# A graph network's second norm on TensorE instead of VectorE, with unused products beside it

## The diff under test

For nodes and for the second edge pass the second norm becomes a product. With a = tanh(...) in rows, `(a - mean) * g1 * rstd + be1` is written as `rstd * (a @ ((I - 1/D) * g1) + std * be1)`: `w1z` holds that matrix and below it the row `be1`, and the rows get their `std` as a 97th column. The tile is transposed, copied to SBUF and multiplied as the two products before it are, and VectorE multiplies the product by `rstd` and adds the residual, which is loaded a second time from DRAM. Scaling by `g1` and the addition of `be1` on VectorE go. The products of a node tile now share bank 0 (first and second) and bank 1 (third). The chain is one step longer. The unused products: five a step in the first edge pass as before, four in the second (none before), two in all other steps with nodes (none before).

```diff
-END = NU + 6
+END = NU + 7
+        w1z = sb("w1z", [DA, D])
+            dve.scalar_tensor_tensor(out=w1z[0:D, :], in0=ident[0:D, 0:D], scalar=-1.0 / D, in1=g1b[0:D, :],
+                                     op0=ALU.add, op1=ALU.mult)
...
# SyncE
+            def load_residual(u):
+                if u.within(NU):
+                    if (u - R).exists:
+                        sp.wait_ge(node.s_o.sem, node.s_o.upto(u - R))
+                    sp.dma_start(node.x1[:, u.slot], node_rows(x, u)).then_inc(node.x1_in[u.slot], 16)
...
# ScalarE, the chain of nodes
-                if c is node and (t - 5).within(n):
-                    relu_x1(c, 0, G, t - 5, t)
+                if c is node and (t - 4).within(n):
+                    copy_ut(0, DA, c.s_tp3, c.s_ut3, t - 4, 4)
                 if t.within(n):
                     tanh(c.a1[:, t.slot, :, 0:D], k, c.rstd[0][:, w, 0:G], c.s_q1, c.s_a1, t)
+                if c is node and (t - 6).within(n):
+                    relu_x1(c, 0, G, t - 6, t)
...
# TensorE
+            def node_chain(t):
+                c, n, a1, a2 = node, NU, t - 2, t - 4
+                if t.within(n):
+                    turn(c.u[:, t.c % 2], 0, DA, c.s_tp1)
+                if a1.within(n):
+                    turn(c.a1[:, a1.slot, :, 0:DA], 1, DA, c.s_tp2)
+                if t.within(n):
+                    pe.wait_ge(c.s_ut1.sem, c.s_ut1.upto(t))
+                if a2.within(n):
+                    pe.wait_ge(c.s_a2_std.sem, c.s_a2_std.upto(a2))
+                    turn(c.a2[:, a2.slot], 0, DA, c.s_tp3)
+                if t.within(n):
+                    product(0, w0, c.s_q1)
+                if a2.within(n):
+                    pe.wait_ge(c.s_ut3.sem, c.s_ut3.upto(a2))
+                    product(1, w1z, c.s_q3, of=4)
+                if a1.within(n):
+                    pe.wait_ge(c.s_ut2.sem, c.s_ut2.upto(a1))
+                    if t.within(n):
+                        pe.wait_ge(c.s_a1.sem, c.s_a1.upto(t))
+                    product(0, w1n, c.s_q2, of=1)
...
-            def busy(s):
+            def busy(s, n):
                 if (s - 1).exists:
                     pe.wait_ge(node.s_ut1.sem, node.s_ut1.upto(s - 1))
-                for _ in range(5):
+                if (s - 5).exists:
+                    pe.wait_ge(node.s_ut3.sem, node.s_ut3.upto(s - 5))
+                for _ in range(n if s.number != 0 else 0):
                     pe.matmul(TPS[0][:, :], ident[0:DA, :], ut[0:DA, 0, :], start=True, stop=True)
             def step(s):
                 if (s - S1).within(EU):
-                    busy(s)
-                chain(node, 0, s, NU)
+                    busy(s, 5)
+                elif (s - S2).within(EU):
+                    busy(s, 4)
+                elif s.within(NU):
+                    busy(s, 2)
+                node_chain(s)
...
+                if k.within(EU + 1):                 # second edge pass, k = t - 2
+                    turn(e2.a2[:, k.slot, :, 0:DA], 3, DA, e2.s_tp3, mk)
...
+                    product(3, w1z, e2.s_q3, mk)
...
# VectorE, rstds: beside the series
                 for g in range(G):
-                    series(s, 1 + g)
-                    if beside:
-                        scaled(node, u, 1, G, w, g)
-                series(s, 5)
-                if (s - 2).within(NU):
-                    add_be1(node, s - 2)
+                    series(s, 2 + g)
+                    if rows:
+                        i = product_row(node, u, 1, 1, g)
+                    if held and g < G - 1:
+                        hold_link(k, G - 2 - g)
...
+            def product_row(c, u, q, b, g):
+                o = G if c is node else 0
+                return dve.scalar_tensor_tensor(out=c.x1[:, u.slot, g, :], in0=qv(q, g),
+                                                scalar=c.rstd[b][:, u.c % 2, o + g:o + g + 1], in1=c.x1[:, u.slot, g, :],
+                                                op0=ALU.mult, op1=ALU.add)
```

More of the change, by code:

```diff
@@ L63 @@
 S3 = S2 + EU + 7
-END = NU + 6
+END = NU + 7
 END3 = EU + 4
-STATS = NU + 5
+STATS = NU + 6
 LNS = 2 * (2 * G + 3 * G)
@@ L270, in __init__ @@
             def __init__(self, name, step0, columns, sets):
-                self.x = ring(name + "_x") if name != "e2" else edge.x
+                self.x = ring(name + "_x") if name != "e2" else None
                 self.u = ring(name + "_u", DA if name != "e2" else DZ, 2)
                 self.a1 = ring(name + "_a1", DZ) if name != "e2" else None
-                self.a2 = ring(name + "_a2", D) if name != "e2" else edge.a1[:, :, :, 0:D]
+                self.a2 = ring(name + "_a2", DA if name == "node" else D) if name != "e2" else edge.a1
                 self.x1 = ring(name + "_x1") if name != "e2" else edge.x1
@@ L283, in __init__ @@
                 self.nb = sb(name + "_nb", [P, 2, G])
-                self.z = sb(name + "_z", [P, G, D])
+                self.z = sb(name + "_z", [P, G, D]) if name == "edge" else None
                 self.loaded = (ring_sems(name + "_loaded") if name != "e2"
@@ L293, in __init__ @@
                 self.s_h = sem(name + "_h") if name != "e2" else s_rowin.again(1)
-                self.s_z = sem(name + "_z") if name != "e2" else s_cntin.again(1)
+                self.s_z = None if name == "node" else sem(name + "_z") if name != "e2" else s_cntin.again(1)
                 self.s_tp1, self.s_ut1, self.s_q1 = (sem(f"{name}_{k}") for k in ("tp1", "ut1", "q1"))
@@ L300, in __init__ @@
                     self.s_relu = sem(name + "_relu")
-                self.s_xb = sem(name + "_xb") if name != "e2" else s_falls.again(1)
+                self.s_xb = None if name == "node" else sem(name + "_xb") if name != "e2" else s_falls.again(1)
+                if name == "node":
+                    self.x1_in = ring_sems("node_x1_in")
+                    self.s_a2_std, self.s_tp3, self.s_ut3, self.s_q3 = (
+                        sem(f"node_{k}") for k in ("a2_std", "tp3", "ut3", "q3"))
+                if name == "e2":
+                    self.s_a2_std, self.s_tp3, self.s_ut3, self.s_q3 = (
+                        k.again(EU) for k in (edge.s_a1_std, edge.s_tp2, edge.s_ut2, edge.s_q2))
                 if name != "edge":
@@ L337, in build @@
         hd3, sums3 = xd, sums
-        eg3, ab3, ex3, ln3 = node.z, node.h[:, 0], edge.z, node.h[:, 1]
+        eg3, ab3, ex3, ln3 = edge.u[:, 0, :, 0:D], node.h[:, 0], edge.z, node.h[:, 1]
         firsts, masked, masked2 = (msg[:, :, :].rearrange("p g d -> p (g d)")[:, k * P:(k + 1) * P]
@@ L419, in build @@
         in3_loaded = hd_stored.again((0, EU + 1, 16))
-        sum3_stored = sum_stored.again((0, EU, 16))
+        sum3_stored = rows_in.again((0, EU, 16))
         s_ix3, s_ixput3 = s_ix1.again(EU), s_now.again(2 * SEARCH)
         s_tp3, s_ut3, s_q3 = (c.again(EU) for c in (edge.s_tp1, edge.s_ut1, edge.s_q1))
-        s_tanh3, s_abs3, s_ea3, s_ln3 = (c.again(EU) for c in (edge.s_a1, edge.s_ut2, edge.s_a2, edge.s_h))
+        s_tanh3, s_ea3, s_ln3 = (c.again(EU) for c in (edge.s_a1, edge.s_a2, edge.s_h))
+        s_abs3 = e2.s_ut3.again(EU + 1)
         s_m3, s_gt3 = s_msg.again(EU), edge.s_x1.again(EU)
@@ L550, in load2, with load_residual2 @@
                     sp.dma_start(zd2[:, u.slot, 0:n, :], edge_rows(z_dst, u)).then_inc(zd2_loaded[u.slot], 16)
+            def load_residual2(u):
+                if u.within(EU + 1):
+                    n = 1 if u.j is None and u.c == EU else G
                     if (u - R).exists:
-                        sp.wait_ge(e2.s_xb.sem, e2.s_xb.upto(u - R))
-                    sp.dma_start(e2.x[:, u.slot, 0:n, :], edge_rows(x_dst, u)).then_inc(e2.loaded[u.slot], 16)
+                        sp.wait_ge(e2.s_o.sem, e2.s_o.upto(u - R))
+                    sp.dma_start(e2.x1[:, u.slot, 0:n, :], edge_rows(x_dst, u)).then_inc(e2.loaded[u.slot], 16)
             def load_overlay(u):
@@ L868, in _, with copy_ut @@
         def _(act):
-            def copy_ut(k, n, before, ready, u):
+            def copy_ut(k, n, before, ready, u, to=None):
                 act.wait_ge(before.sem, before.upto(u))
-                nc.scalar.copy(ut[0:n, k, :], TPS[k][0:n, :]).then_inc(ready.sem, 1)
+                nc.scalar.copy(ut[0:n, k if to is None else to, :], TPS[k][0:n, :]).then_inc(ready.sem, 1)
             def tanh(to, k, scale, before, ready, u, n=G):
@@ L926, in chain @@
                     tanh(c.a1[:, t.slot, :, 0:D], k, c.rstd[0][:, w, 0:G], c.s_q1, c.s_a1, t)
+                if c is node and (t - 6).within(n):
+                    if (t - 8).exists:
+                        act.wait_ge(c.s_o.sem, c.s_o.upto(t - 8))
+                    relu_x1(c, 0, G, t - 6, t)
                 if (t - 2).within(n):
-                    if (t - 2 - R).exists:
+                    if c is edge and (t - 2 - R).exists:
                         act.wait_ge(c.s_x1.sem, c.s_x1.upto(t - 2 - R))
```

(110 more changed lines are left out.)

69 lines of the change are left out of this document (28 added, 41 removed).

## The program it belongs to

```python
h = relu(ln(x))
# two graph convolutions, each with self loops:
for W, b, g, be in ((W0, b0, g0, be0), (W1, b1, g1, be1)):
    h = segment_sum((h @ W)[src] * norm, dst) + b
    h = tanh(h)
    h = (h - mean(h)) * rsqrt(var(h) + 1e-5)
    h = h * g + be                      # the second time: "the second norm"
x = x + h
h = relu(ln(x))
x = x + gated_edge_layer(h, src, dst, edge_attr)   # sigmoid and softplus of two products
```

## The kernel as it stood

| what | value |
|---|---|
| median of 3 runs | 2698.74 us (2698.7 to 2704.01) |
| the profiled execution's own time | 2700.19 us |
| its span in the profile | 2698.4 us |
| busy: VectorE (DVE) | 2405.2 us, 89% |
| busy: ScalarE (ACT) | 1960.5 us, 73% |
| busy: TensorE (PE) | 1927.9 us, 71% |
| busy: GpSimd (POOL) | 1234.0 us, 46% |
| mean granted TensorE clock | 0.713 of full speed |

### Its profile

One profiled execution on the slowest core, in us unless ns is written; L12 is line 12 of the kernel. 1 busy time (PEld: TensorE's weight loads), 2 busy tenths in 40 slices (PEclk: granted clock), 3 DMA queues, 4 the chain that ended last, 5 costly groups with the idle time before them and its releaser, 6 DMA issues.

```text
span 2698.4 us, 49663 instructions
## 1 busy us (share of the span) xinstructions
PE 1927.9 (71%) x9351; PEld 1616.7 (60%) x9351; DVE 2405.2 (89%) x10909; ACT 1960.5 (73%) x6192; POOL 1234.0 (46%) x1489
## 2 busy tenths in 40 slices
PE   3777588877887777676666666666777777589895
PEld 2776456555555555565555555556666666477674
DVE  6999889999999999899999999998999999666664
ACT  2888578888888888766666666667777777477775
POOL 0000176666666664044434434422565562066665
PEclk9878689999999999555555555555555555598987
DMA  5222133343434343233333333332555553266663
GB/s 167 87 89 92 37 97 108 113 122 113 124 111 125 113 120 107 83 112 122 122 119 121 122 121 116 122 98 87 163 153 157 158 154 108 79 166 163 164 159 90
DMA packets 413091, 322.48 MB, mean 120 GB/s; under 512 B 270482, under 2 KB 400301, under 8 KB 412801
## 3 DMA queue, kind: packets, MB, share of 16 engines
q1 hardware_dynamic: 381365, 288.58, 35.0%
q0 software_dynamic: 31584, 32.51, 5.7%
HBM read 182.14 MB, written 161.66 MB: 127 GB/s over the span
## 4 chain that ended last, share of the span: by engine, by line
DVE 33%; ACT 28%; PE 27%; issue 9%; DMA 1%; SPq 1%; DVEq 0%; POOL 0%; ACTq 0%; POOLq 0%
PE q L1028 14%; DVE bn_all L1450 7%; PE tp L1023 7%; ACT node_a L877 5%; ACT node_u L898 4%; ACT node_h L884 3%; ACT ut L872 3%; PE tp L1115 3%; DVE sums L1609 3%; DVE node_x L1559 2%; ACT edge_h L884 2%; ACT edge_a L877 2%; DVE edge_x L1559 2%; DVE e_u L1795 2%; PE q L1162 2%
## 5 line engine op out<-in xcount | busy, mean ns | idle before, releaser
L1028 PE MATMUL q<-w,ut 97*128 97x96 f32 x2354 | 457.5, 356 | 169.5 <-ACT ut L872 130.3
L872 ACT COPY ut<-tp 97x512 f32<-97x512 f32 (+1 forms) x590 | 336.8, 598 | 292.9 <-PE tp L1023 291.6
L1028 PEld LDWEIGHTS q<-w,ut 97*128 97x128 f32 x2354 | 399.8, 257 | 224.2 <-ACT ut L872 177.9
L1023 PE MATMUL tp<-ident,node_u 128*97 128x128 f32 x784 | 188.8, 383 | 421.9 <-ACT node_u L898 299.2
L877 ACT ACTIVATE node_a<-q,rstd_all 128x96 f32<-128x96 f32 x1568 | 395.4, 347 | 94.9 <-PE q L1028 94.2
L1023 PEld LDWEIGHTS tp<-ident,node_u 128*97 128x97 f32 x784 | 140.5, 233 | 480.8 <-ACT node_u L898 341.8
L1028 PE MATMUL q<-w1n,ut 97*128 97x96 f32 x1960 | 373.3, 355 | 1.8 <-ACT ut L872 1.8
L1028 PEld LDWEIGHTS q<-w1n,ut 97*128 97x128 f32 x1960 | 352.4, 269 | 3.1 <-ACT ut L872 3.1
L671 POOL DMA_INDIRECT zs<-z_dst,ixr x196 | 255.2, 1302 | 136.5 <-DMA zs<-z_src 69.3
L884 ACT ACTIVATE node_h<-node_x,node_nb,rstd_all 128x96 f32<-128x96 f32 x784 | 303.6, 468 | 6.8 <-DVE node_nb L1509 6.8
L671 POOL DMA_INDIRECT edge_x<-in_x_dram,ixr x196 | 256.9, 1311 | 89.2 <-issue 68.2
(11 more groups left out here) (287 smaller groups left out, 4554.4 us busy)
## 6 DMA issues: line engine op xcount, KB each, us to landing
node_x<-in_x_dram SPq DMA_DIRECT2D x196, 192.0 KB
out_dram<-node_o SPq DMA_DIRECT2D x196, 192.0 KB, 2.0
sum_tab<-sums SPq DMA_DIRECT2D x98, 192.0 KB, 1.9
hs<-h_src SPq DMA_DIRECT2D x98, 192.0 KB, 3.2
xd<-src_rows SPq DMA_DIRECT2D x25, 512.0 KB, 3.5
z_src<-edge_a SPq DMA_DIRECT2D x49, 196.0 KB, 2.6
z_dst<-ad SPq DMA_DIRECT2D x49, 196.0 KB, 2.7
zs<-z_src SPq DMA_DIRECT2D x49, 196.0 KB, 2.5
```

Of the source, the lines that this page charges most:

```text
L872: nc.scalar.copy(ut[0:n, k, :], TPS[k][0:n, :]).then_inc(ready.sem, 1)
L1023: i = pe.transpose(TPS[k][0:n, g * P:(g + 1) * P], rows[:, g, :], ident[:, :])
L1028: i = pe.matmul(qv(k, g), ut[0:w.shape[0], k, g * P:(g + 1) * P], w[:, :], start=True, stop=True)
```

## Expected

VectorE was taken to set the pace where edges are in the pipeline, with TensorE the new limit of the second pass. Terms summed as 2699 - 10 - 59 + 8 = 2638 us; predicted 2640 us, range 2560 to 2720.

## On the chip

New time over old: 1.0439, so slower.

The changed kernel took 2816.47 us (median of 4 runs, 2814.53 to 2833.72) against 2701.38 us before in the same comparison: ratio 1.0439, 95% interval 1.0394 to 1.0483. It is 4.4% slower. The profiled execution took 2814.53 us, its span is 2812.8 us. VectorE's busy time fell from 2405.2 to 2109.5 us, as meant; the mean granted clock rose from 0.713 to 0.921.

A forecast was written before the change was run, and what follows sets the result against it.

The forecast's parts named there:

- The prices of single operations: New product and scalings: 0.13 us a TensorE pass, 0.31 us a VectorE scaling, 0.55 us an addition, 0.59 us a ScalarE copy.
- VectorE's relief: Per node tile and second edge pass tile: four scalings and an addition off VectorE, one tiny operation back, about 1.6 us less.
- The second edge pass: VectorE falls by 3.3 us, TensorE becomes the limit at 12.1 us; 12.6 us a step instead of 13.8, 59 us less.
- The third pass: Later node steps: ScalarE's loop tied with VectorE; the copy adds 0.59 us, the higher clock returns about as much: no gain.
- The first pass: First edge pass: VectorE could go to 13.4 us, TensorE rises to 14.0; 15.1 us a step expected, 10 us less over 49.
- where edges are in the pipeline, VectorE sets the pace: Both edge passes: VectorE, busy 98.2 and 97.0 of 100 us, sets steps of about 15.3 and 13.8 us.
- The extra step: One more pipeline step was expected to cost 8 us.
- The way to slower that was named: TensorE limits both edge passes, waits unhidden: 16.3 and 13.8 us a step, 2755 us in all; chance of slower 0.20.

## Looking back

### Why the prediction was wrong

The main cause of the slowdown is an order on VectorE, not the work added or removed. The change put a third copy on ScalarE and moved its relu of the residual behind the first tanh, and put the wait for the carried rows ahead of VectorE's series for 1/sqrt, where the output sum, which waits for that relu, already stood. In the third pass this made the loop from sum to series, transposes, copies, product, tanh, relu and sum again, round VectorE, TensorE and ScalarE, the one that sets the step: 9.93 us a step for 7.80 before, +103.2 us of the 114 us that the span grew by. With the output sum and the carried rows behind the series, the same instructions took 7.43 us a step there and 2687.0 us in all, 0.9954 times the kernel before (0.9938 to 0.9971).

The prediction, 2640 us with 0.73 for faster, point by point:

- **The prices of single operations were right, VectorE's relief was too large.** 0.13 us a pass and 0.31 us a row operation were expected; 0.138 and 0.31 were measured. But the relief was summed from mean durations, which overlap: 1.6, 3.3 and 1.6 us a step were expected in the three passes, and VectorE's busy time fell by 1.1, 2.3 and 1.0 (295.7 us in all).
- **The second edge pass was right in size, in part by luck.** 59 us less were expected, 62.4 less measured (13.52 to 12.12 us a step, clock 0.50 to 1.00). TensorE was to become the limit with 12.1 us of work a step; it was busy 10.8 us, as was VectorE, so its work alone does not make the 12.12 us. That both parts count, the relief of VectorE and the clock, was only half tested: with the unused products alone, put into the kernel before, the pass stayed at 13.53 us at a clock of 0.76.
- **The third pass was the step that failed.** "The copy adds 0.59 us and the higher clock returns about as much: no gain" counted ScalarE's own loop and put the overlap with VectorE at nothing: it took for granted that VectorE, with less to do, would keep ahead. VectorE had been tied to ScalarE by the relu all along, with short waits (1.5 us in 100 us), which became 39.5 us in 100. Not 0.59 us but 2.6 us a step were added between ScalarE's first copy and the relu (1.34 to 3.95 us); the transposes ahead of it returned 0.9, and the stretch from sum to the column of `node_u` took 0.4 more. The diff shows both the relu's new place behind the tanh and the work on the carried rows (`hold_link`) among the series; what the series waits for could have been followed there.
- **The first pass was wrong in sign**: 10 us less expected, 43.8 more measured (15.15 to 16.13 us a step). The sentence that failed is "where edges are in the pipeline, VectorE sets the pace". In the traces neither ScalarE nor TensorE waits for VectorE there. In 140 us of the first pass ScalarE's waits were, before and after:

```profile
ACT ut L872 <- PE tp L1023: 11.5, 10, 1.2
ACT ad L877 <- PE q L1028: 5.1, 10, 1.3
```

```profile
ACT ut L894 <- PE tp L1048: 13.3, 18, 1.2
ACT ad L899 <- PE q L1053: 3.3, 8, 0.4
ACT node_a L899 <- PE q L1053: 2.5, 9, 0.3
```

  In both, ScalarE waits for TensorE alone and not once for VectorE, which was 98% busy before and is 85% busy now. ScalarE was busy 13.27 us a step before and is 13.95 after (530.61 and 557.93 us over the 40 middle steps); with its waits that makes the step. In these 40 steps TensorE too waits for ScalarE alone, in both kernels, and VectorE for ScalarE's relu of the edges, 6.9 us before and 72.8 after. So a copy more on ScalarE reads as a longer step. This is read from the traces and was not shown by a run, and the cause stays open: moving that copy to VectorE made the pass slower still, 17.41 us a step, and put a new wait for a transpose on VectorE.
- **The extra step** at the end was right: 8 us expected, 8.3 more from step 195 to the end.
- **The way to slower that was named**, TensorE as the limit of both edge passes, was not the one that made the loss. Its number for the first pass, 16.3 us a step, came close (16.13), with TensorE busy 13.2 us of it and waiting for ScalarE. But the second pass got faster, the third was not in it, and with the two unused products taken out of the steps of node rows alone the kernel got slower still, 2887.99 us.

The Trainium skill (Perfetto Trace Analysis, Identifying the Most-Contended Engine) advises to optimize the engine with the highest occupancy first. In the second pass that served: VectorE was 97% busy, and its relief beside the unused products gave 1.4 us a step. In the third, where it was 96.5% busy, the change that took 1.0 us of busy time off it gave 0.37 us a step once the waits stood right, and cost 2.13 us before that. Occupancy named a busy engine, not the loop that set the step.

### What to carry to other kernels

When engines run fixed orders over a pipeline of steps, a change has to be read as waits as well as durations: for the operation that the next step hangs on, list everything that stands ahead of it on its engine and what each of these waits for, and see whether one of them is made from this operation's own output a step ago. An operation with a late input belongs behind what others wait for, not in front of it. And whether an engine that is 97% busy sets the pace is read from the other engines' waits: here TensorE's waits named VectorE in the second pass, where its relief paid (52.4 us in 40 steps before), and in the first no wait of TensorE or ScalarE did.

### What the runs showed of the hardware

The granted clock went with the length of the step around the same work of TensorE: with the same instructions, two unused products a step among them, the third pass ran at a mean of 0.80 in steps of 9.93 us and at 1.00 in steps of 7.43 us, when only VectorE's order differed. With four unused products, the second pass ran at 1.00 in the changed kernel (12.12 us a step, TensorE busy 89%) and at 0.76 in the kernel before with them put in (13.53 us, 83%), where TensorE had less other work. A mean between 0.5 and 1 is a mixture of the two levels: in the third pass after, the four records of the two unused products took 1.91 us in 32 of the 40 middle steps and 3.67 us in the other 8. So a longer wait went along with a lower clock here.
